# The query transfers of an on-chip relayout move from SyncE's queue to ScalarE's

## The edit

SP issues the key transfers of every quad as before. The two query transfers of a quad are issued by ACT, at fixed places of its own program: in the steady loop behind the second, third and fourth inverse norm of the item (quads 0, 1, and then 2 and 3 together). Where ACT also rounds the next layer's weights, quads 2 and 3 come after that. Data, sizes, buffers and semaphores stay the same.

```diff
         @block.sync
         def _(sp):
-            def pair_heads(n, j):
-
-                src_k, src_q = laid_k[:, j % 2], laid_q[:, j % 2]
+            def pair_keys(n, j):
+
+                src_k = laid_k[:, j % 2]
                 if n:
                     sp.wait_ge(scored, QUADS * (n - 1) + j + 1)
                 sp.wait_ge(laid, PROJ * n + 2 * j + 1)
@@
-                sp.wait_ge(laid, PROJ * n + 2 * j + 2)
-                for ab in range(2):
-                    sp.dma_start(q_pairs[ab:P:2, j], src_q[:, ab]).then_inc(paired[j], 16)
@@
             for n in range(ITEMS):
                 for j in range(QUADS):
-                    pair_heads(n, j)
+                    pair_keys(n, j)
@@
+            def pair_queries(n, j):
+
+                src_q = laid_q[:, j % 2]
+                if n:
+                    act.wait_ge(scored, QUADS * (n - 1) + j + 1)
+                act.wait_ge(laid, PROJ * n + 2 * j + 2)
+                for ab in range(2):
+                    nc.scalar.dma_start(q_pairs[ab:P:2, j], src_q[:, ab]).then_inc(paired[j], 16)
@@
                     invert_norms(0, m // 2 - 1)
+                if m >= 4 and m % 2 == 0:
+                    pair_queries(0, m // 2 - 2)
             invert_norms(0, QUADS - 1)
+            pair_queries(0, 2)
+            pair_queries(0, 3)
@@
                 if makes:
                     square(n, 5)
                     invert_norms(n, 1)
+                    pair_queries(n, 0)
                     square(n, 6)
                     copy_windows(n, 2)
                     square(n, 7)
                     invert_norms(n, 2)
+                    pair_queries(n, 1)
                     invert_norms(n, 3)
                 if prepares(it):
                     round_next_weights(layer_of(it) + 1)
+                if makes:
+                    pair_queries(n, 2)
+                    pair_queries(n, 3)
```

## What the kernel has to compute

```python
def attn_layer(x, Wqkv, qs, ksc, Wo):          # x: (sequences, 256, 128), 16 heads of 64
    q, k, v = split(x @ Wqkv)                   # per head
    q = l2norm(q) * qs
    k = l2norm(k) * ksc
    q = q * cos * scale + rotate_half(q) * sin * scale
    k = k * cos * inv + rotate_half(k) * sin * inv
    out = local_attention(q, k, v)              # windows of 32, each sees itself and the one before
    return merge_heads(out) @ Wo
for i in range(6):
    x = attn_layer(shift_tokens(x), Wqkv[i], ...) + x
    x = ffn_layer(shift_tokens(x), ...) + x     # layer norm, gated GELU
```

## The kernel as it stood

| what | value |
|---|---|
| time, median of 3 runs | 676.59 us (673.37 to 677.14) |
| the profiled execution's own time | 681.01 us |
| its span on the slowest core (core 6) | 679.2 us, all cores 663.0 to 679.2 us |
| granted TensorE clock, mean of each core | 0.941 to 0.960 |
| PE busy | 601.5 us (89%) |
| DVE busy | 447.0 us (66%) |
| ACT busy | 376.0 us (55%) |
| POOL busy | 326.2 us (48%) |
| `k_pairs` transfers | 192, 64 KB each, 2.0 us from issue to landing (median) |
| `q_pairs` transfers | 96, 128 KB each, 2.1 us from issue to landing (median) |

### Its profile

How to read it: one execution, slowest core, us unless ns; L and a number is a source line. 1 busy time by engine, 2 the same in 40 slices (tenths; PEclk the granted TensorE clock), 3 DMA queues, 4 the chain that set the end, 5 groups by cost and what they waited for, 6 DMA issues and landing times. The chain is left out here.

```text
span 679.2 us, 13829 instructions; the slowest of 8 cores (663.0 to 679.2 us)
## 1 busy us (share of the span) xinstructions
PE 601.5 (89%) x5130; PEld 461.1 (68%) x5130; DVE 447.0 (66%) x902; ACT 376.0 (55%) x711; POOL 326.2 (48%) x312
## 2 busy tenths in 40 slices
PE   3997799886679999799999999799998999999785
PEld 2665566555448787687867878578786878778563
DVE  4774534735847678586977769587785968868512
ACT  2865645543435574566747576375755657475512
POOL 4302000000836776297844779257782777548200
PEclk9997859996988999999999999899998999999967
DMA  8100000000261303422133312603025130302100
GB/s 238 39 2 0 1 1 1 1 2 0 55 227 35 94 1 102 183 62 65 29 100 158 98 29 63 223 14 97 16 77 209 36 91 8 102 18 78 49 0 15
DMA packets 32610, 44.47 MB, mean 65 GB/s; under 512 B 5280, under 2 KB 31520, under 8 KB 31776
## 3 DMA queue, kind: packets, MB, share of 16 engines
q1 hardware_dynamic: 32544, 43.59, 21.3%
HBM read 18.14 MB, written 0.26 MB: 27 GB/s over the span
## 5 line engine op out<-in xcount | busy, mean ns | idle before, releaser
L976 POOL TENSOR_TENSOR f_sqs<-f_sq 128x256 f32<-128x256 f32 x96 | 78.5, 821 | 157.2 <-ACT f_sq L1056 155.7
L986 POOL TENSOR_TENSOR f_rot<-f_up,f_vp 128x512 f32<-128x512 f32 x96 | 130.0, 1363 | 20.3 <-DVE f_laid_k L1221 18.8
L1475 PE MATMUL f_plast<-f_y_t,t_w_vo 128*128 128x256 f32 x384 | 93.1, 388 | 0.6 <-ACT f_y_t L1104 0.6
L993 POOL TENSOR_TENSOR f_prob<-f_prob,f_rden 128x512 f32<-128x512 f32 x48 | 52.5, 1093 | 81.6 <-DVE f_rden L1243 81.5
L1210 DVE TENSOR_TENSOR f_up<-f_pqk,t_straight 128x512 f32<-128x512 f32 x96 | 65.8, 686 | 37.0 <-ACT f_sq L1056 24.4
L1475 PEld LDWEIGHTS f_plast<-f_y_t,t_w_vo 128*128 128x128 f32 x384 | 74.8, 195 | 12.0 <-ACT f_y_t L1104 1.4
L1056 ACT ACTIVATE f_sq<-f_pqk 128x512 f32<-128x512 f32 x96 | 57.2, 596 | 41.9 <-PE f_pqk L1364 40.7
L1211 DVE TENSOR_TENSOR f_vp<-f_pqk,t_crossed 128x512 f32<-128x512 f32 x96 | 65.2, 679 | 0.0
L1362 PE MATMUL f_pqk<-f_xs_hi,t_wqk_hi 128*128 128x256 f32 x192 | 65.0, 338 | 0.0
L1376 PE MATMUL f_plast<-f_sqs,t_head_ones 128*128 128x256 f32 x192 | 57.1, 388 | 6.7 <-POOL f_sqs L976 6.7
L461 ACT ACTIVATE a_prob<-a_ps,a_negmax 128x128 f32<-128x128 f32 (+1 forms) x128 | 46.9, 426 | 23.4 <-DVE a_negmax L583 14.9
(11 more groups left out here) (177 smaller groups left out, 1260.9 us busy)
## 6 DMA issues: line engine op xcount, KB each, us to landing
t_raw<-w_layers SPq DMA_DIRECT2D x6, 2632.0 KB, 10.6
t_k_pairs<-f_laid_k SPq DMA_DIRECT2D x192, 64.0 KB, 2.0
t_q_pairs<-f_laid_q SPq DMA_DIRECT2D x96, 128.0 KB, 2.1
a_w<-w_attn SPq DMA_DIRECT2D x1, 772.0 KB, 6.0
t_trig<-consts SPq DMA_DIRECT2D x1, 512.0 KB, 7.4
a_x<-x SPq DMA_DIRECT2D x1, 256.0 KB, 2.8
out<-stream SPq DMA_DIRECT2D x1, 256.0 KB, 2.3
t_ident<-consts SPq DMA_DIRECT2D x1, 64.0 KB, 2.5
```

The source lines that it names most:

```text
L976: nc.gpsimd.tensor_tensor(out=sqs[:, m % 2], in0=sq[:, m % 2, 0], in1=sq[:, m % 2, 1], op=ALU.add)\
L986: nc.gpsimd.tensor_tensor(out=rot[:, k % 3], in0=up[:, m % 2], in1=vp[:, m % 2, ::-1, :], op=ALU.add).then_inc(rotated, 1)
L1475: last = nc.tensor.matmul(p_att, w_vo[:, layer_of(it) % 2, head, :], y_t[:, head, :], start=(head == 0), stop=(head == HEADS - 1))
```

## Measured

New time over old: 0.9923, so faster.

The kernel took 672.05 us (median of 20 runs, 668.4 to 679.93) against 677.2 us before (median of 20 runs). The ratio is 0.9923, with a 95% interval of 0.9896 to 0.9951: 0.8% faster. The profiled execution after has a span of 669.0 us on its slowest core. In some executions the cores of one die run at a lower granted clock and the time is longer; ratios, and means over several executions, leave these out.

The account below looks back on a forecast made before the run. SP's one-after-the-other issue of six transfers per quad was taken to hold TensorE's last scores; -6 us of waits, +1.3 and +1 us on ACT, about -4 us against 677.2 us, gave 672.5 us, between 664 and 682.

Parts of the forecast that it names:

- The main cause: Before a quad's scores: SP's series of six transfers loses 1.25 us per quad, so the last pair lands about 2.5 us early.
- the whole wait: TensorE's last scores of a quad, held by the query transfer: 9.4 us in eight waits, all falling away.
- What moved: On SP, the keys of quads 2 and 3 go out 1.25 to 2.5 us earlier, the queries in parallel.
- The example: Last quad of one item: four key issues took 3.38 us, query issues 1.25 us, and its scores waited 0.49 us.
- The size of the removal: TensorE's 9.4 us of query waits: part replaced by the next wait behind, about two thirds, 6 us, gained.
- ACT's cost: Issues on ACT, 1.25 us per quad, mostly in idle time: 1.3 us over eleven items, about 1 us where weights are rounded.
- The rival: Issues on two queues hold each other up, 2.5 us per late query pair on ACT: about 684 us; chance of slower 0.23.

## Review

### Why the prediction was right in its sum and wrong in its terms

The forecast was 672.5 us and about 4 us gained; 672.05 us and a ratio of 0.9923 (5.2 us) were measured. That the sum came out so near is in part luck: a cost of 2.3 us on ACT that was charged did not come, and a loss of 2.15 us in one item that was not charged did. By its steps (an item is one layer of one sequence, 12 to a core, and its step the time from the rounding of its input to that of the next item; a quad is four of its 16 heads, numbered 0 to 3):

**The main cause, forecast and shown.** The prediction said that SP's row of six issues per quad holds the last quad's queries back, and that moving queries to ACT lets them land about 2.5 us before they are needed. In the trace before, quad 3's scores started 0.05 us behind the landing of its queries in most items. After the change quad 3's queries are sent 3.4 to 4.4 us earlier in items 2, 4, 6 and 8 and land 2.5 to 2.8 us ahead in items 4, 6 and 8 (3.3 us in item 2; means of the cores). With only the queries of quads 2 and 3 moved, the kernel took 667.06 us (ratio 0.9857) and the steps of items 2, 4, 6 and 8 were 37.67 us in the mean against 39.16 us before; with only those of quads 0 and 1 moved it gained nothing (ratio 1.0047, 39.20 us). Sending the last queries ahead of the last keys on SP gained nothing that its interval shows (0.9978 [0.9931, 1.0024]): the scores then waited for keys. The cost was that SP's row leaves the end of quads 2 and 3 no slack. In item 2 before, each core's step was 37.66 us, the value after the change, plus its wait for these queries (0.84 to 2.55 us), plus 0.15 to 0.17 us.

**The wait has two parts.** The prediction put the whole wait down to the row. The records show two parts. The transfers usually land 2.1 us after issue, but quad 3's queries took 3.0 to 3.8 us (mean of the cores) in items 2, 5, 6 and 9, and quad 2's 3.5 to 3.8 us in items 4, 8 and 11. TensorE waited for queries for 6.8 us on the mean core (9.4 us on the slowest); had every transfer landed within 2.15 us, an estimate from these records gives 2.7 us. So the row alone makes up about 40% of the wait, and transfers that land late make up the rest. After the change some still land late (3.1 us in item 4, 2.9 us in item 8, for quad 3), but nobody waits for them any more. With quad 3's queries sent ahead of its keys on SP, TensorE waited 1.0 us in item 2 (mean of the cores), all of it for keys that landed late.

**What moved.** The keys of quads 2 and 3 were to go out 1.25 to 2.5 us earlier. Those of quad 2 went out as before (0.0 us), since SP had been waiting for them to be laid out, and those of quad 3 1.1 to 1.6 us earlier. The example from which the prediction read the row, 3.38 us for four key issues, was a long one: the first issue took 1.46 us of it, and in most items the four took 2.47 us.

The Trainium skill, in "DMA: Bandwidth & Descriptors", section "Issuing engines are not separate DMA queues", says that a second issuing engine saves only the sequencer's time to start the DMA, "which is usually small relative to the DMA itself". The trace agrees on what is saved, as a transfer lands no sooner from the second queue (median 2.1 us from SP, 2.1 to 2.3 us from ACT), and differs on its weight here: six issues take 3.7 us (2.47 + 1.24), more than one transfer. Quad 1 in item 4 on core 6 before:

```profile
340.71 2.47 SPq L935 DMA_DIRECT2D t_k_pairs<-f_laid_k  x4
343.22 1.24 SPq L939 DMA_DIRECT2D t_q_pairs<-f_laid_q  x2
```

**The size of the removal.** The prediction counted 6 us, two thirds of the 9.4 us of waits. Both factors were off, in opposite directions. The 9.4 us are the slowest core's, where the mean core waited 6.8 us; and of these not two thirds but about all came back, and more where the clock had fallen behind a wait: 5.85 us in items 2, 4, 6 and 8, 1.5 us each, and 1.4 us behind the last rounding, where the mean core had waited 0.7 us. The odd items had little to give. There GpSimd splits the next layer's weights just ahead of the softmax, and TensorE waits for it with or without the change; their steps do not fall below 39.78 us. In item 7 no core had waited for queries at all (39.79 us before and after). In items 5 and 9 the mean core had waited 0.25 and 0.57 us, and 0.16 and 0.42 us came back. After, in item 5:

```profile
390.75 4.70 POOL L184 TENSOR_TENSOR t_wqk_lo<-t_raw,t_wqk_hi 128x1024 fp32r<-128x1024 f32 x2 [1.88 <-ACT t_wqk_hi L178]
395.40 1.05 POOL L990 TENSOR_TENSOR f_prob<-f_prob,f_rden 128x512 f32<-128x512 f32 x1
```
```profile
396.50 0.66 PE L1458 MATMUL f_pturn<-t_ident,f_prob 128*128 128x128 f32 x4 [0.40 <-POOL f_prob L990]
397.21 0.39 PE L1426 MATMUL f_pscore<-t_mask,t_ident_b 128*128 128x256 bf16 x2
```

Quad 3's scores stand behind that transpose in TensorE's program, so queries that land before it is done find nobody waiting. Where they land later, the wait counts in odd items as well. In item 9 before, on core 2, whose step was 40.51 us:

```profile
551.64 0.39 PE L1411 MATMUL f_pscore<-t_mask,t_ident_b 128*128 128x256 bf16 x2 [0.88 <-DMA t_q_pairs<-f_laid_q]
```

A wait is worth its length, and more where the clock falls behind it. On core 6 before, item 6 took 42.17 us, with this in it:

```profile
436.09 0.58 PE L1411 MATMUL f_pscore<-t_mask,t_ident_b 128*128 128x256 bf16 x2 [2.78 <-DMA t_q_pairs<-f_laid_q]
436.60 1.93 PE L1419 MATMUL f_pscore<-t_k_pairs,t_q_pairs 128*32 128x128 f32 x32
```

The 32 score matmuls took 1.93 us where they take 1.08 us at full clock. The wait of 2.78 us cost 4.51 us over the 37.66 us of this item after the change.

**ACT's cost, wrong.** The prediction charged ACT 1.25 us an issue pair, sticking out by 0.12 us in each item and by more where weights are rounded, 2.3 us in all. The trace after shows none of it: ACT's issues begin 0.06 us after the start of the exponential ahead of them and run beside it, and the idle time before the next square is 1.12 us against 1.13 us. The engine was taken to do nothing else while it issues; that was the faulty step. Only where quad 3's pair was slow to issue (2.0 to 2.9 us on some cores in items 4, 8 and 11) did the exponential behind it start late, by 0.2 to 0.6 us in six cases.

**A loss that was not forecast.** The step of item 3 grew from 39.79 to 41.94 us in the mean of the cores and to 45.81 us on core 0, the slowest. `lay`, DVE's write of a quad's keys or queries into the buffer that the transfers read, may start for quad 3 only when quad 1's queries have left that buffer. Sent by ACT the second of the two took 3.3 to 4.1 us to land in this item, on all eight cores; sent by SP, with only quads 2 and 3 on ACT, it took 2.1 us, and item 3 was 39.79 us again. Leaving quads 0 and 1 on SP removed the loss, and moving only them brought it (41.83 us). On core 0 after, DVE, POOL and PE, and the 6 us behind (busy time of PE, PEld, DVE, ACT and POOL, granted clock, DMA share, GB/s):

```profile
306.82 0.69 DVE L1236 SCALAR_TENSOR_TENSOR f_laid_k<-f_rn,f_rot 128x512 f32<-128x512 f32 x1 [2.83 <-DMA t_q_pairs<-f_laid_q]
307.43 2.85 DVE L1236 SCALAR_TENSOR_TENSOR f_laid_q<-f_rn,f_rot 128x512 f32<-128x512 f32 x1
```
```profile
307.01 5.47 POOL L184 TENSOR_TENSOR t_wqk_lo<-t_raw,t_wqk_hi 128x1024 fp32r<-128x1024 f32 x2 [1.88 <-ACT t_wqk_hi L178]
```
```profile
311.19 1.19 PE L1526 MATMUL f_pqk<-f_xs,t_mean_w 128*128 128x256 f32 x2 [3.04 <-DVE f_xs L1292]
```
```profile
311.00:317.00 6.00, 5.81 (x44) 4.04 (x47) 3.08 (x7) 2.32 (x5) 2.52 (x2) 0.50 0.14 45
```

Three delays stand on one another. DVE waits 2.83 us for the queries. Its next `lay`, now started after GpSimd's weight split, takes 2.85 us instead of 0.68 us. TensorE, idle for 3.04 us, runs at half its clock (0.50) for the next 6 us. Cores 2 and 6 went the same way (44.27 and 44.55 us). Core 1, like the other four, had only the first delay: its `lay` began just ahead of the split and took 0.68 us, and its item 3 took 40.13 us.

```profile
306.93 0.68 DVE L1236 SCALAR_TENSOR_TENSOR f_laid_q<-f_rn,f_rot 128x512 f32<-128x512 f32 x1
```
```profile
307.32 4.84 POOL L184 TENSOR_TENSOR t_wqk_lo<-t_raw,t_wqk_hi 128x1024 fp32r<-128x1024 f32 x2 [1.89 <-ACT t_wqk_hi L178]
```

The Trainium skill, in "SBUF — State Buffer", section "SBUF: two separate sides", states that a DVE operation with two SBUF inputs and a GpSimd operation that reads SBUF take a shared port pair in turn, and that whichever starts first holds it for its whole instruction. The cores agree with it: 2.84 to 2.85 us on the three where GpSimd was first, 0.68 to 0.69 us on the five where DVE was.

The same wait of `lay` stands in item 10, 1.7 to 1.9 us before and 2.0 to 2.3 us after, and that step grew by 0.46 us. With the queries of quads 0 and 1 left on SP it took 37.88 us.

**The rival.** Issues on two queues were to hold each other up, with 2.5 us for a query pair and 684 us in all. A pair took at most 1.25 us on ACT in 331 of 384 cases, also while SP was issuing, and over 2 us in nine; the median landing rose from 2.1 to 2.3 us for quads 2 and 3. As a rule the rival did not come.

What stays open: why some transfers land late. In item 3 an instruction fetch of 16 KB (a packet of q8) started on all eight cores 1.6 to 2.5 us after ACT's first issue of quad 1's pair, and so before its landing; when SP sent the pair, the fetch started 2.9 us or more after the issue and met no landing. In item 10 a fetch meets quad 1's pair from either queue, and it lands late from either (4.0 us from SP before, 3.6 us from ACT after). Before, 76 of the 80 query pairs with a transfer that took over 3 us had such a fetch start while they were in flight, and so had 4.3 of the 6.8 us of TensorE's waits. No run took a fetch away, so this link is argued from the records and not shown.

### What to carry to other kernels

Where several transfers gate one consumer, add up the issues of the engine that sends them and see which transfer ends the row; here only what shortened the row ahead of that one was worth moving, and a turned order inside the row only renamed the wait. Move no more than that: a transfer that is early enough on its old queue can come late on the new one and, if a buffer's reuse hangs on it, cost more than it could give. See also in which iterations the gating transfer lands late, as slack ahead of the consumer hides that too. Before a wait is credited, see what stands behind it in each kind of iteration; here the odd items had GpSimd as the next bound close by and returned 0 to 0.4 us, where items 2, 4, 6 and 8 returned 1.5 us each.

### What the runs showed of the hardware that was not expected

- Issuing a DMA from ACT did not hold up an activation that had begun: the issue (1.20 us for two) started 0.06 us after the activation did, which took its usual 0.63 us.
- A wait of TensorE can be paid twice. With the same work behind it, the core that waited 0.53 us kept the full clock and the one that waited 0.89 us was granted half (0.50) from 351 to 354; their item steps were 38.35 and 40.32 us.
- Landings have a tail that goes with instruction fetches. Over the key and query transfers of all cores after the change, 124 of the 426 during whose flight a q8 packet started took over 3 us to land, and 30 of the other 1,878; before, 111 of 381 and 30 of 1,923.
- A 2,632 KB load issued before a small transfer's last issue was done pushed its landing from 2.4 us to 6.2 to 9.3 us, on four of eight cores. On two others the load also began just ahead of the last issue's end, and it landed in 2.7 us.
